# Attention: two PSUM banks that trade the roles of values and sums between the two halves of the queries

**Profile.** How to read it: one execution, slowest core, us unless ns; L and a number is a source line. 1 busy time by engine, 2 the same in 40 slices (tenths; PEclk the granted TensorE clock), 3 DMA queues, 4 the chain that set the end, 5 groups by cost and what they waited for, 6 DMA issues and landing times.

```text
span 2937.0 us, 60711 instructions
## 1 busy us (share of the span) xinstructions
PE 2710.4 (92%) x18414; PEld 1983.1 (68%) x18414; DVE 1603.2 (55%) x3002; ACT 1105.1 (38%) x2141; POOL 1373.4 (47%) x1058
## 2 busy tenths in 40 slices
PE   5999999998799999999979999999988999999997
PEld 5885555694788565578578756657757875565874
DVE  4576777252647666625165667752426566675342
ACT  2214555424222455532421255552332224555232
POOL 5233555626333455653623355564462425556355
PEclk9999999999999999999999999999999999999999
DMA  4142221257533222125744321212673432111367
GB/s 152 67 154 78 57 52 31 88 159 218 178 103 132 65 56 55 29 94 177 227 150 136 121 50 47 51 43 89 196 231 118 149 114 56 43 47 39 104 207 231
DMA packets 195658, 322.74 MB, mean 110 GB/s; under 512 B 20624, under 2 KB 104592, under 8 KB 194896
## 3 DMA queue, kind: packets, MB, share of 16 engines
q1 hardware_dynamic: 172560, 245.49, 28.0%
q0 software_dynamic: 22848, 74.21, 8.1%
HBM read 209.51 MB, written 110.10 MB: 109 GB/s over the span
## 4 chain that ended last, share of the span: by engine, by line
PE 77%; issue 7%; DVE 6%; POOL 3%; ACT 3%; DMA 3%; DVEq 0%; ACTq 0%; POOLq 0%; SPq 0%
PE ps L1177 15%; PE ps L1324 12%; PE ps L1196 10%; PE ps L1237 10%; PE ps L1256 10%; PE ps L1265 5%; PE ps L1354 3%; PE ps L1161 3%; PE ps L1367 3%; PE ps L1201 2%; PE ps L1109 2%; PE ps L1130 2%; ACT work L751 2%; DMA x_hi<-z_dram 1%; PE ps L1275 1%
## 5 line engine op out<-in xcount | busy, mean ns | idle before, releaser
L969 DVE TENSOR_REDUCE mx<-ps 128x1 f32<-128x512 f32 (+3 forms) x1216 | 741.0, 653 | 375.6 <-PE ps L1201 237.9
L751 ACT ACTIVATE work<-ps 128x512 f32<-128x512 f32 (+3 forms) x1536 | 657.0, 497 | 599.5 <-PE ps L1237 512.4
L1237 PE MATMUL ps<-ring,kst 98*128 98x512 f32 (+3 forms) x1536 | 526.1, 385 | 14.2 <-ACT work L751 11.7
L1196 PE MATMUL ps<-kst,ring 96*128 96x512 f32 (+3 forms) x1536 | 497.4, 372 | 9.2 <-DVE mx L969 8.6
L1177 PE MATMUL ps<-x_hi,ring 128*128 128x512 f32 x1280 | 401.9, 395 | 0.0
L1237 PEld LDWEIGHTS ps<-ring,kst 98*128 98x128 f32 x1536 | 276.3, 191 | 159.7 <-ACT work L751 89.2
L569 POOL TENSOR_SCALAR_AFFINE_SELECT work<-work 128x512 f32<-128x512 f32 x256 | 161.7, 634 | 429.0 <-ACT work L751 429.0
L1196 PEld LDWEIGHTS ps<-kst,ring 96*128 96x128 f32 x1536 | 278.3, 191 | 108.8 <-DVE mx L969 36.8
L1256 PE MATMUL ps<-work,vg 128*32 128x512 f32 (+3 forms) x3072 | 300.5, 509 | 50.6 <-POOL work L569 26.3
L579 POOL TENSOR_TENSOR trig<-trig,work 128x1024 f32<-128x1024 f32 x128 | 301.9, 2377 | 14.2 <-ACT work L751 14.2
L1324 PE MATMUL ps<-ring,x_hi 128*128 128x256 f32 x1536 | 284.8, 285 | 2.5 <-DVE h L1041 2.5
(11 more groups left out here) (127 smaller groups left out, 4123.0 us busy)
## 6 DMA issues: line engine op xcount, KB each, us to landing
raw<-chunks_dram SPq DMA_DIRECT2D x118, 512.0 KB, 3.7
ring<-qk_dram SPq DMA_DIRECT2D x192, 256.0 KB, 4.1
qk_dram<-r_hi SPq DMA_DIRECT2D x80, 256.0 KB, 2.0
qk_dram<-attn SPq DMA_DIRECT2D x80, 256.0 KB, 2.7
y_dram<-x_hi SPq DMA_DIRECT2D x32, 512.0 KB, 3.3
y_dram<-x_lo SPq DMA_DIRECT2D x32, 512.0 KB, 6.0
x_hi<-z_dram SPq DMA_DIRECT2D x16, 1024.0 KB, 7.7
out_dram<-h SPq DMA_DIRECT2D x32, 512.0 KB, 5.6
```

The costliest lines, as they stand in the source:

```text
L751: act.activation(work[:, n % 3, j, 0:w], ps[:, S_BANKS[(GQ * n + j) % 3], 0:w], ACT.Exp, scale=SCALE).then_inc(e_set, 1)
L969: v.tensor_reduce(out=mx[:, 1 - u, j:j + heads, qt, kh], in_=bank[:, 0:heads * w].rearrange("p (j n) -> p j n", j=heads), axis=AX_X, op=AL ...
L1196: last = mm_(bank[:, w * j:w * j + w], ring[0:96, 4 * (1 - u) + j0 + j, P * qt:P * qt + P], kst[0:96, 1 - u, H * kh:H * kh + w], start=Tru ...
L1237: mm_(ps[:, S_BANKS[(GQ * n + j) % 3], 0:w], kst[0:98, u, P * kt:P * kt + P], ring[0:98, 4 * u + j, q0:q0 + w], start=True, stop=True).the ...
```

**Timings so far.**

| | before |
|---|---|
| time, median of 3 runs | 2947.07 us (2943.89 to 2947.53) |
| profiled execution: time, span | 2938.71 us, 2937.0 us |
| TensorE busy (matmul) | 2710.4 us, 92% |
| VectorE busy | 1603.2 us, 55% |
| ScalarE busy | 1105.1 us, 38% |
| GpSimd busy | 1373.4 us, 47% |
| mean granted clock of TensorE | 0.975 of full speed |

**Reference program.**

```python
q = _apply_rope(q, cos, sin)
k = _apply_rope(k, cos, sin)
k = jnp.repeat(k, GROUPS, axis=1)
v = jnp.repeat(v, GROUPS, axis=1)
scale = 1.0 / jnp.sqrt(jnp.asarray(HD, hidden_states.dtype))
logits = jnp.einsum('bhqd,bhkd->bhqk', q, k) * scale
causal = jnp.tril(jnp.ones((q_len, q_len), dtype=bool))
logits = jnp.where(causal[None, None], logits, jnp.finfo(logits.dtype).min)
attn = jax.nn.softmax(logits, axis=-1)
out = jnp.einsum('bhqk,bhkd->bhqd', attn, v)
out = out.transpose(0, 2, 1, 3).reshape(bsz, q_len, NH * HD)
return out @ Wo.T
```

**Change tried.** For the first half of the queries the values go to bank 4 and the sums to bank 5, as before; for the second half the values go to bank 5 and the sums to bank 4. The first matmul of the values of a half waits for VectorE's first transpose of the half before (`o_rd`), which reads the bank of the sums; it waited for the product (`o_nm`). The first matmul of the sums of a half now waits for the product of the half before, which reads the bank of the values. `o_rd` starts at 3, so the counts that VectorE waits for rise by 3.

```diff
--- before.py
+++ after.py
@@ -128,6 +128,7 @@
 F_BANKS = [6] * 4 + [0, 6] * 2
 V_BANKS = [0, 1, 4, 5]
 S_BANKS = [0, 1, 2]
+A_BANKS = [(4, 5), (5, 4)]
 M_BANKS = [3, 6, 7]
 P_BANKS = [0, 1, 2, 4]
 V_TURNS = {0: T - 2, 3: T - 1}
@@ -821,6 +822,7 @@
             dve.sem_inc(mx_rd, 3)
             dve.sem_inc(p_cos, 4)
             dve.sem_inc(o_nm, 1)
+            dve.sem_inc(o_rd, 3)
             dve.sem_inc(op_set, 8)
             dve.sem_inc(dn_set, 4)
             dve.sem_inc(f_set, 2)
@@ -987,16 +989,16 @@
                     if step == 0:
                         gate(o_ps, k + 1)
                         gate(o_lo, k + 1)
-                        v.transpose(rden[:].rearrange("p c i -> p (c i)"), ps[:, 5, :]).then_inc(o_rd, 1)
+                        v.transpose(rden[:].rearrange("p c i -> p (c i)"), ps[:, A_BANKS[qh][1], :]).then_inc(o_rd, 1)
                     if step == 1:
-                        gate(o_rd, k * 3 + 1)
+                        gate(o_rd, k * 3 + 1 + 3)
                         v.reciprocal(rcol[:], rden[:, :, 0:1]).then_inc(o_rd, 1)
                     if step == 2:
-                        gate(o_rd, k * 3 + 2)
+                        gate(o_rd, k * 3 + 2 + 3)
                         v.transpose(rden[:], rcol[:].to_broadcast([P, H // HD, HD])).then_inc(o_rd, 1)
                     if step == 3:
-                        gate(o_rd, k * 3 + 3)
-                        v.tensor_tensor(attn[:, qh, :], ps[:, 4, :], rden[:].rearrange("p c i -> p (c i)"), ALU.mult).then_inc(o_nm, 1)
+                        gate(o_rd, k * 3 + 3 + 3)
+                        v.tensor_tensor(attn[:, qh, :], ps[:, A_BANKS[qh][0], :], rden[:].rearrange("p c i -> p (c i)"), ALU.mult).then_inc(o_nm, 1)
 
 
                 gate(trig_in, (b + 1) * 32)
@@ -1248,21 +1250,23 @@
                     if n == 0:
                         pe.wait_ge(vg_set, gi + 1)
                     if kt == 0:
-                        pe.wait_ge(o_nm, gi * 2 + qh + 1)
+                        pe.wait_ge(o_rd, (gi * 2 + qh) * 3 + 1)
                     pe.wait_ge(e_set, gi * NEXP + GQ * n + GQ + 3)
                     if n in DIAG:
                         pe.wait_ge(e_mask, gi * len(DIAG) + DIAG.index(n) + 1)
                     for j in range(GQ):
-                        mm_(ps[HD * j:HD * j + HD, 4, c0:c0 + w], vg[:, u, kt, :], work[:, n % 3, j, 0:w],
+                        mm_(ps[HD * j:HD * j + HD, A_BANKS[qh][0], c0:c0 + w], vg[:, u, kt, :], work[:, n % 3, j, 0:w],
                             start=kt == 0, stop=kt == 4 * qh + 3, skip_group_check=True)
 
-                def sums(n):
+                def sums(g, n):
 
                     qh, kt = STEPS[n]
                     q0, w = step_range(n)
                     c0 = q0 - H * qh
+                    if n in (0, SUM_FIRST):
+                        pe.wait_ge(o_nm, (b * NKV + g) * 2 + qh + 1)
                     for j in range(GQ):
-                        last = mm_(ps[HD * j:HD * j + HD, 5, c0:c0 + w], ones[:], work[:, n % 3, j, 0:w],
+                        last = mm_(ps[HD * j:HD * j + HD, A_BANKS[qh][1], c0:c0 + w], ones[:], work[:, n % 3, j, 0:w],
                                    start=n in (0, SUM_FIRST), stop=n == 3, skip_group_check=True)
                     if n == 3:
                         last.then_inc(o_ps, 1)
@@ -1272,7 +1276,7 @@
                     gi = b * NKV + g
                     pe.wait_ge(a_set, gi * NADD + NADD)
                     for j in range(GQ):
-                        last = mm_(ps[HD * j:HD * j + HD, 5, :], ones[:], acc[:, j, :], start=False, stop=True, skip_group_check=True)
+                        last = mm_(ps[HD * j:HD * j + HD, A_BANKS[1][1], :], ones[:], acc[:, j, :], start=False, stop=True, skip_group_check=True)
                     last.then_inc(o_ps, 1)
 
                 def gathered(g, u, n, first=False):
@@ -1284,7 +1288,7 @@
                             weighted(g - 1, 1 - u, NSTEP + m, False)
                     for m in WEIGHTED[n]:
                         if sums_of(m % NSTEP) and (m >= 0 or not first):
-                            sums(m % NSTEP)
+                            sums(g if m >= 0 else g - 1, m % NSTEP)
                     if n == 0 and not first:
                         sums_added(g - 1)
```

**Outcome.** Faster: a run takes 1.1% less time than it did.

The changed kernel takes 2912.73 us (median, 2906.61 to 2918.38), the kernel before 2945.48 us in the same comparison: a ratio of 0.9892, 95% interval 0.9867 to 0.9917, or 32.75 us less.

A forecast was written before the change was run, and what follows sets the result against it. TensorE, 92% busy, was taken to bound the attention. Of 23.9 us of waits in 24 places, 16 us (0.65 kept each) to 24 us (all kept) would be won; 17 us was taken: 2930 us, range 2921 to 2942.

The forecast's parts named there:

- at the first half GpSimd's mask releases the values: First matmul of the values, first half of a group: held by GpSimd's mask, not by VectorE; no gain counted there.
- at the second half the wait goes and most of it stays won: Values of the second half, 24 middle groups: the wait of about 1.0 us goes entirely, 0.65 kept, 16 us.
- waits for VectorE's queue hand back 0.2 to 0.4 us: Third score matmul for the maxima, after the second half's values start: 0.2 to 0.4 us returns as a wait for maxima.
- the moved wait of the sums costs nothing: Sums waiting for the product: no cost, behind mask-held values at the first half, two thirds of a group later at the second.
- The forecast way to a slower kernel: VectorE's PSUM reads stretch product and maxima about 0.3 us beyond the gain, 24 times: about 2954 us; chance of slower 0.04.

**Why the prediction was wrong, and where it was right.**

**The main cause.** In the middle groups (six of a batch's eight, between the first and the last) the values of both halves, not of the second alone, waited for VectorE's product: 38.0 us of idle time of TensorE in 48 places (23.9 us in 24 at the second half, about 14.1 us in 24 at the first). Without these waits the middle groups take 34.3 us less. With only the second half freed the kernel took 2930.15 us (ratio 0.9937), with only the first half freed 2930.06 us (0.9947), with both 2912.73 us (0.9892), and with the banks swapped and both waits kept 2949.06 us (1.0017). The two halves bring 0.63% and 0.53%, together 1.16% beside the 1.08% of the change. The middle groups of the first batch took 236.94 us before, 232.32 us with only the second half freed, 232.47 us with only the first, 228.39 us with both, and 236.40 us with the banks swapped and both waits kept.

**The step that failed: that at the first half GpSimd's mask releases the values.** The prediction took this from the trace of the kernel before, which shows 0.60 us of idle time ahead of the first half's values and names the mask as what ended it; so it counted nothing for the first half. The trace named the wrong engine. A mask ended at 327.04 us, the product at 326.92, and the values started at 327.06; the trace put the idle time down to the one that ended later, the mask of step 2, but these values are those of the group's steps 0 and 1 and don't read it. With that mask put off in the kernel before until 5 us after the values had started, the wait was still 0.61 us and stood against the product. The term left out is what the forecast fell short by, some 16 us (17 us forecast, 32.75 measured): freeing the first half alone brought 0.53% of 2947 us, 15.6 us. The Trainium skill's page "Perfetto Trace Analysis" (Optimization Strategy) advises to find the gaps, identify the semaphore behind each and the instruction that updates it, and adds that it may make sense to check the source for the dataflow. That agrees with this case: the trace's naming alone misplaced 14.1 us, and the order of the masks in the code shows it.

**That at the second half the wait goes and most of it stays won: right.** The forecast was 0.65 us kept of 1.0 in each of 24 groups, 16 us, and 17 us was taken. With the second half alone freed the gain was 0.63%, 18.6 us, 0.77 us a group.

**That waits for VectorE's queue hand back 0.2 to 0.4 us: right in kind, and in size in the stretch where it was expected.** They don't show as idle time of the matmuls, whose wait for maxima is 8.6 us before and after; they show ahead of the loads of weights. What the matmuls of the scores for the maxima, loads included, waited for in the kernel before (us, times):
```profile
  DVE mx L969: 45.4, 126
...
  DVE m_lo L982: 4.0, 24
```
and in the changed kernel:
```profile
  DVE mx L971: 50.1, 137
...
  DVE m_lo L984: 7.5, 24
```
That is 8.2 us more, 0.34 us for each of the 24 groups. In one group the stretch from the turned maxima to the next values took 4.92 us in the changed kernel (338.69 to 343.61), where it had taken 4.62:
```profile
342.16 0.28 PE L1207 MATMUL ps<-ident,negm 128*16 128x128 f32 x1
...
346.78 1.93 PE L1256 MATMUL ps<-work,vg 128*32 128x512 f32 x16
```
The whole period gave back less: 38.0 us of waits removed and 34.3 us won leave 0.15 us a group. Where the rest was won back isn't shown.

**That the moved wait of the sums costs nothing: right, though one reason was wrong and one figure.** At the first half the prediction had the mask hold the values back, and the sums with them. The values no longer wait, and their own 1.5 us ahead of the sums is enough: the sums started at 326.06 us and the product had ended at 325.07. At the second half the sums come 13.3 us after the values (336.83 and 350.09), a third of a group and not two thirds; the product had ended at 337.75.

**The forecast way to a slower kernel, that VectorE's reads stretch beside TensorE's writes: not seen.** The product took 0.69 us with the values of the other half being written and 0.69 us without, and the three maxima behind it 1.88 us after 1.87. The Trainium skill's page "PSUM — Partial Sum Buffer" (PSUM bank collisions raise a hardware error) has it that accesses of two engines to different banks run clean, without that error. The trace agrees as far as times go: the product reads the bank of the values of one half while TensorE writes the other bank, at the same 0.69 us, and the two blocks of values take 1.71 and 1.93 us after 1.71 and 1.92.

**What to carry to other kernels.**

Where two accumulators are read at different times, the next round can begin in the one that is free first, and the roles can alternate: here a transpose of 0.70 us instead of a chain of four operations stood before the next matmul, for no extra PSUM. Before a wait is counted as another engine's, ask by the code what the instruction waits for. A releaser that the trace names is a candidate, not a proof: here the one named had ended 0.02 us before the start and the true one 0.14 us. A wait for VectorE's queue can show at the loads of weights, with no idle time of the matmuls, as it did here.

**What the runs showed beside this.**

The granted clock of TensorE fell in some of the last groups of a batch. Four stretches of the changed kernel: two of the first batch's last group, then about the same work in the third batch:
```profile
core 0: us, PE busy (x) PEld busy (x) DVE busy (x) ACT busy (x) POOL busy (x), PEclk, DMA share, GB/s
513.00:516.00 3.00, 2.17 (x14) 0.80 (x18) 0.78 (x2) 2.89 (x6) 2.64 (x2) 0.87 0.02 7
516.00:519.00 3.00, 3.00 (x24) 0.86 (x16) 0.00 (x0) 0.00 (x0) 3.00 (x3) 0.57 0.51 146
1949.00:1952.00 3.00, 2.17 (x13) 0.85 (x17) 1.40 (x2) 3.00 (x8) 1.98 (x2) 1.00 0.04 11
1952.00:1955.00 3.00, 2.86 (x32) 1.11 (x24) 0.00 (x0) 0.93 (x4) 3.00 (x3) 1.00 0.24 68
```
In both batches TensorE was busy for 2.17 of 3.00 us, with 0.83 us of idle time for ScalarE's exponentials; then the clock fell in the first and stayed full in the third. The 0.57 is a mean: from 516 to 518 us it was 0.50, the lower of its two levels (1.2 GHz), and from 519 us it was full again. The last group's period, from its first matmul of the added sums to the next, was 35.5 us in the first batch and 32.7 in the third. It was 32.7 or 32.8 us in three of four batches in the profiled execution of the kernel before, and in one of four in that of the changed kernel, and 34.4 to 35.9 us in the others; so the comparison of the two spans alone (25.5 us) understates the gain, by 3 us from these groups, and the middle groups or the medians have to be taken. How much of the scatter between executions this makes, and what decides whether the clock falls, wasn't tried.
